# Edge features of layer 1 numbered partition by partition in a four-layer graph network kernel on one Trainium2 core

## The chip, the core and the metric

The kernel is one program on one core of a Trainium2 chip. The core has five engines with queues of their own: TensorE (PE, with its weight loads as PEld), VectorE (DVE), ScalarE (ACT), GpSimd (POOL) and SyncE (SP), and 16 DMA engines that they share. SP and ACT issue plain DMAs (queues q1 and q10 in the profile), GpSimd issues indirect ones (q0). The metric is the device time of one execution in microseconds; less is better.

## The reference

A graph of 6250 nodes with 128 features and 206250 directed edges, sorted by destination, goes through four layers. Each layer takes `h = relu(layernorm(x))`, works on it along the edges, and adds the result to `x`. The change touches layer 1, whose sum over the edges takes in 128 features of every edge:

```python
src = jnp.concatenate([_s, _d, _loop])
dst = jnp.concatenate([_d, _s, _loop])
_o = jnp.argsort(dst, stable=True)

h = jnp.maximum(_layernorm(x, axis=-1), 0.0)
x = x + _L1_gnn_ref(h, edge_attr_128, src, dst, W1, b1, W2, b2)

def _L1_gnn_ref(node_feat, edge_feat, src, dst, W1, b1, W2, b2):
    m = node_feat[src] + edge_feat
    neigh = jax.ops.segment_sum(m, dst, num_segments=node_feat.shape[0])
    h = 2.0 * node_feat + neigh
    h = h @ W1 + b1
    h = jnp.where(h > 0, h, 0.01 * h)
    return h @ W2 + b2
```

Layer 0 is attention over the edges, layer 2 a sum of `h` over the edges with two batch norms, layer 3 a sum of `h[src]` weighted by `edge_weight`.

## The kernel before

The nodes stand in 49 tiles of 128. Sums over edges are made dense: a table `counts[t]` in memory holds, for node tile `t`, how many edges run between each of its 128 nodes and every other node, as 128 x 6272 numbers in f16, and a layer multiplies such tiles with `h`. The program is a row of stages, each a block that ends when all engines have come to its end; a stage can't start before the slowest engine of the one before has drained.

**The weights of layer 3** go into a dense matrix by scatter: 1612 indirect DMAs of GpSimd, each adding 128 numbers of 4 bytes to memory. `scatter_weights` (L395) spreads them over the stages by the table `SHARES`: 414 in the stage of layer 1 named "in". Scatter `n` first waits for the landing of scatter `n - 4` (L402), so four are in flight at most.

**`count_stage`** (L471) makes the count tables. GpSimd clears the matrix of layer 3 with 50 large DMAs; VectorE compares keys (L605, L613), TensorE multiplies (L679), ScalarE copies the result (L714), and SP stores a tile (L560). Beside that SP loads, one tile a time, the packed rows (destination and source in one number) of the 36 x 128 = 4608 edges from the tile's first edge on (L556), into `rows_f`. Edge `k * 128 + e` of the tile stands in row `t % 3 * 36 + k`, column `t // 3 * 128 + e`: 36 runs of 512 B. After the last tile VectorE takes the destination out of them (L624), subtracts the tile's first node (L625; the shift of every row and group is made at L617 to L622), and counts those inside the tile for a check that the windows hold all edges (L633 to L642). TensorE turns the keys, 17 pieces of 108 x 128 (L690), and ScalarE copies them to `feature_keys` (L722), where column `t // 3 * 108 + t % 3 * 36 + k` has the keys of slot `k` of tile `t`, edge `e` on partition `e`.

**`dense_in_stage`** (L762) is the edge sum of layer 1. For each tile, TensorE multiplies the count tile with `h` in three bf16 parts, 49 products of 128 x 384 (L808), and then adds the edge features: for each of 36 slots VectorE makes a 128 x 128 matrix of zeros and ones from the keys (L841), and TensorE multiplies it with the slot's 128 rows of features in fp32 (L815). Four buffers hold the features of one tile, nine slots each, and ACT's queue loads them:

```python
act.dma_start(loads[h], edge_features[bass.ds(at + h * part * P, part * P), :]
              .rearrange("(k e) f -> e k f", e=P)).then_inc(features_loaded[h], 16)
```

A quarter's load waits until the products of the same quarter of the tile before are done (`hot_used`, L795). SP loads the count tile of tile `t` (L786) into one of two buffers when the products of tile `t - 2` are done. VectorE merges the two sums of a tile (L827 to L831) while the next is under way. GpSimd issues its 414 scatters beside all of this.

Of the kernel before, what the change touches and what calls it, by code (L numbers as in the profile page):

```python
# [33 lines left out]
ROWS_F = 3 * FEATURE_SLOTS  # L34
GROUPS_F = -(-HI // 3)
# [435 lines left out]
def count_stage(nc, c):  # L471
# [11 lines left out]
    rows_f = take(GROUPS_F * P).bitcast(I32)  # L483
    off_f = take(GROUPS_F * P)
# [8 lines left out]
    first_i, first_f, fq, term = (column[:, k:k + 1] for k in range(4))  # L493
    first_i = first_i.bitcast(I32)
# [3 lines left out]
    shift_f = take(GROUPS_F)  # L498
    group_i = take(GROUPS_F).bitcast(I32)
# [13 lines left out]
    with semaphores(nc, "c_") as sem:  # L513
        blocks_gathered = [sem(f"blocks_gathered{q}") for q in range(4)]
        features_loaded, rows_cleared, iotas_made = sem("features_loaded"), sem("rows_cleared"), sem("iotas_made")
# [3 lines left out]
        f_made, f_turned, f_copied = sem("f_made"), sem("f_turned"), sem("f_copied")  # L519
        counts_made, summed, eps_spread, iotas_read = sem("counts_made"), sem("summed"), sem("eps_spread"), sem("iotas_read")  # L520
        starts_stored, starts_back = sem("starts_stored"), sem("starts_back")
        with nc.Block() as block:
            @block.gpsimd
            def _(pool):
# [5 lines left out]
                nc.gpsimd.iota(first_i, [[1, 1]], base=0, channel_multiplier=1).then_inc(iotas_made, 1)  # L530
                nc.gpsimd.iota(group_i, [[1, GROUPS_F]], base=0, channel_multiplier=0).then_inc(iotas_made, 1)
# [5 lines left out]
                nc.gpsimd.memset(rows_f[:, (GROUPS_F - 1) * P:], FAR_NODE * 8192).then_inc(rows_cleared, 1)  # L537
# [9 lines left out]
            def _(sp):  # L547
# [17 lines left out]
            def _(dve):  # L565
# [22 lines left out]
                dve.wait_ge(iotas_made, 4 + SLOTS_B)  # L588
# [64 lines left out]
            def _(pe):  # L653
# [31 lines left out]
                for j in range(0, GROUPS_F, per_bank):  # L685
                    bank = c.psum[6 + j // per_bank % 2]
                    if j // per_bank >= 2:
                        pe.wait_ge(f_copied, j // per_bank - 1)
# [898 lines left out]
```

## Time and profile before

| | us |
|---|---|
| median of 3 runs | 4563.82 (4562.47 to 4565.82) |
| the profiled execution, its own time | 4559.5 |
| its span in the trace | 4557.7 |
| TensorE busy | 3696.9 (81%) |
| VectorE busy | 2266.2 (50%) |
| ScalarE busy | 1142.6 (25%) |
| GpSimd busy | 2614.3 (57%) |
| `count_stage`, from its first DMA to the start of the next stage | 45 to 680 |
| `dense_in_stage` | 2292 to 3093 |

Shares of busy time are means over some thirty stages with different limits. A change to two stages is read from what ends last in each of these, and from what stands on each engine at a stage's end. The profile names a queue beside each DMA row, and an engine's idle time stands in the row that follows it, with what ended it.

### The profile page before, as it was taken

How to read it: one execution, taken by the hardware profiler on the slowest of the kernel's cores; microseconds unless marked ns; L12 is line 12 of the kernel's file. 1: busy time of each engine (PE TensorE's matmuls, PEld its weight loads, DVE VectorE, ACT ScalarE, POOL GpSimd, SP SyncE). 2: the span in 40 equal slices, each digit the busy share in tenths (PEclk: the TensorE clock that was granted, in tenths of full speed). 3: DMA queues.
4: the chain of work that ended last, by engine and by line, in shares of the span. 5: the costliest groups of instructions: out<-in, count | busy, mean ns of one | idle time of the engine just before them, and what ended most of it. 6: DMA issues, size and time to landing. Idle time of an engine off the chain costs nothing. (4 is left out here: it accounts for less than half of the span.)

```text
span 4557.7 us, 65781 instructions
## 1 busy us (share of the span) xinstructions
PE 3696.9 (81%) x25023; PEld 2829.7 (62%) x25023; DVE 2266.2 (50%) x6910; ACT 1142.6 (25%) x1394; POOL 2614.3 (57%) x1712
## 2 busy tenths in 40 slices
PE   4777762999999999995389999994588972099997
PEld 3555541777777777774268888882244531099997
DVE  7999993666666666663545555554111024000000
ACT  2555542554555455542300000002100002000000
POOL 2000006877888788774778878886788857600000
PEclk8999996999999999997689999997799986599998
DMA  7999967677667766774289999991799961477774
GB/s 275 407 407 402 400 277 171 123 133 126 116 117 132 128 118 117 130 127 110 29 235 250 252 249 250 249 231 3 122 169 165 168 101 1 89 310 301 290 297 158
DMA packets 1212082, 881.10 MB, mean 193 GB/s; under 512 B 870134, under 2 KB 1156569, under 8 KB 1186426
## 3 DMA queue, kind: packets, MB, share of 16 engines
q1 hardware_dynamic: 696098, 507.18, 39.8%
q0 software_dynamic: 259984, 163.39, 20.4%
q10 hardware_dynamic: 255688, 206.33, 14.7%
q8 instruction: 201, 3.29, 0.3%
q14 instruction: 111, 0.91, 0.1%
HBM read 445.68 MB, written 273.68 MB: 158 GB/s over the span
## 5 line engine op out<-in xcount | busy, mean ns | idle before, releaser
L403 POOL DMA_INDIRECT dense_weights<-edge_w,place x1612 | 2522.7, 1565 | 712.1 <-issue 437.1
L1201 DVE TENSOR_TENSOR arena<-ps,arena 128x512 f32<-128x512 f32 (+1 forms) x637 | 420.4, 660 | 474.4 <-PE ps L1110 471.7
L441 PE MATMUL ps<-arena 128*128 128x128 f32 x4802 | 537.9, 276 | 138.0 <-DMA arena<-dense_weights 138.0
L1100 PE MATMUL ps<-arena 128*128 128x512 f32 (+1 forms) x1274 | 615.3, 573 | 38.4 <-DVE maxima L1183 35.2
L1121 PE MATMUL ps<-arena 128*128 128x129 f32 x4802 | 632.7, 275 | 0.3 <-DVE arena L1201 0.3
L441 PEld LDWEIGHTS ps<-arena 128*128 128x128 f32 x4802 | 537.7, 192 | 138.2 <-DMA arena<-dense_weights 138.2
L1121 PEld LDWEIGHTS ps<-arena 128*128 128x128 f32 x4802 | 582.4, 191 | 1.6 <-issue 0.5
L679 PE MATMUL ps<-arena 128*128 128x294 f16 (+5 forms) x2744 | 441.6, 298 | 154.1 <-DVE arena L613 153.0
L887 PE MATMUL ps<-arena 128*128 128x384 bf16 x2401 | 429.3, 335 | 120.9 <-DMA arena<-edge_counts 95.0
L841 DVE TENSOR_SCALAR arena<-node_numbers,feature_keys 128x128 f32<-128x128 f32 x1764 | 395.1, 319 | 259.5 <-PE ps L815 247.5
L679 PEld LDWEIGHTS ps<-arena 128*128 128x128 f16 x2744 | 316.7, 144 | 278.9 <-issue 123.7
L1110 PEld LDWEIGHTS ps<-ident,arena 128*128 128x128 f32 x2401 | 298.6, 141 | 279.7 <-issue 261.7
L808 PE MATMUL ps<-arena 128*128 128x384 bf16 x2401 | 399.7, 327 | 77.4 <-DMA arena<-edge_counts 77.4
L613 DVE TENSOR_SCALAR arena<-arena 128x392 f16<-128x392 f16 (+3 forms) x1960 | 459.8, 309 | 0.0
L1165 ACT ACTIVATE arena<-arena,shift 128x512 f32<-128x512 f32 (+1 forms) x637 | 393.2, 683 | 257.2 <-DVE shift L1190 257.2
L1183 DVE CUSTOM_DVE_ANT_0 arena<-ps,arena 128x512 f32<-128x512 f32 (+1 forms) x637 | 413.4, 649 | 59.6 <-ACT arena L1153 55.6
L887 PEld LDWEIGHTS ps<-arena 128*128 128x128 f16 x2401 | 228.8, 100 | 321.3 <-DMA arena<-edge_counts 143.1
L1153 ACT ACTIVATE arena<-arena,far_col 128x1536 bf16<-128x1536 f16 x196 | 311.2, 1591 | 415.8 <-DMA arena<-edge_counts 380.2
L815 PEld LDWEIGHTS ps<-arena 128*128 128x128 f32 x3528 | 400.3, 192 | 3.2
L815 PE MATMUL ps<-arena 128*128 128x128 f32 x3528 | 401.9, 275 | 0.0
L714 ACT ACTIVATE arena<-ps 128x784 f16<-128x784 f32 x392 | 323.0, 824 | 271.7 <-PE ps L679 269.0
L808 PEld LDWEIGHTS ps<-arena 128*128 128x128 f16 x2401 | 235.4, 98 | 228.1 <-DMA arena<-edge_counts 77.6
(245 smaller groups left out, 1814.1 us busy)
## 6 DMA issues: line engine op xcount, KB each, us to landing
dense_weights<-arena POOLq DMA_DIRECT2D x49, 3136.0 KB, 36.7
arena<-edge_counts SPq DMA_DIRECT2D x98, 1568.0 KB
arena<-in_edge_attr_dram ACTq DMA_DIRECT2D x196, 576.0 KB
arena<-dense_weights SPq DMA_DIRECT2D x25, 3136.0 KB
edge_counts<-arena SPq DMA_DIRECT2D x49, 1568.0 KB, 11.4
arena<-dense_weights ACTq DMA_DIRECT2D x24, 3136.0 KB
dense_weights<-edge_w,place POOLq DMA_INDIRECT x1612
h_table<-arena SPq DMA_DIRECT2D x16, 640.0 KB
```

Source lines behind the costliest of these rows:

```text
L403: nc.gpsimd.indirect_dma_start(c.dense_weights[:, :], bass.IndirectOffsetOnAxis(ap=c.place[:, j:j + 1], axis=0), c.weight[:, j:j + 1], Non ...
L441: last = nc.tensor.matmul(c.psum[t % 2][:, 0:D], ring[t % depth][:, h * P:(h + 1) * P], rows3[:, h, :], start=(h == 0), stop=(h == HI - 1))
L613: nc.vector.tensor_scalar(hot[n % HOT][:, 0:HI * WIDTH[k]], pattern[:, start_of[k]:start_of[k + 1]], hi_keys[:, q, k, b:b + 1], None, ALU. ...
L679: last = nc.tensor.matmul(banks[b % 3][:, d0:d1, 0:HI], low, spread[:, d0 - FIRST_D[k]:d1 - FIRST_D[k], :], start=(k == opens[e]), stop=(k ...
L808: last = nc.tensor.matmul(dense[:, 0:3 * D], count_tiles[t % 2][:, h, :], c.h_parts[:, h, :, :], start=(h == 0), stop=(h == HI - 1))
L815: last = nc.tensor.matmul(feats[:, 0:D], hots[m % HOT_F], loads[k // part][:, k % part, :], start=(k == 0), stop=(k == FEATURE_SLOTS - 1)) ...
L841: nc.vector.tensor_scalar(hots[m % HOT_F], c.node_f[:, :], c.feature_keys[:, col:col + 1], None, ALU.is_equal).then_inc(hot_ready, 1)
L887: last = nc.tensor.matmul(c.psum[k % 8][:, 0:3 * D], ring[n % depth][:, q, :], c.h_parts[:, t, :, :], start=(t == 0), stop=(t == HI - 1))
L1100: nc.tensor.matmul(ps_score[n % 3][:, 0:m * P], queries[:, t * P:(t + 1) * P], c.ht[:, a * P:(a + m) * P], start=True, stop=True).then_inc ...
L1121: last = nc.tensor.matmul(ps_sum[t % 2][:, 0:D + 1], turned[n % 4][:, q, :], h_rows[:, a + q, :], start=(a + q == 0), stop=(a + q == HI - 1))
L1183: nc.vector.tensor_tensor_reduce(out=score[:, a * P:(a + m) * P], in0=ps_score[n % 3][:, 0:m * P], in1=c.mask_tiles[t % 2][:, a:a + m, :]. ...
L1201: nc.vector.tensor_tensor(turned[n % 4][:, 0:m, :], ps_turn[n % 3][:, 0:m * P].rearrange("p (h d) -> p h d", d=P), c.count_tiles[t % 2][:, ...
```

## The change

The 4608 edges of a tile are numbered another way: edge `p * 36 + k` of the tile is slot `k` on partition `p`. The features of one partition's nine slots of a quarter then lie in one run of 9 x 512 = 4608 B. The edge rows load as 128 runs of 36 numbers (144 B), with partitions and slots already where `feature_keys` wants them, so that VectorE's subtraction writes to `feature_keys` itself; the turns, the copies and the shifts by row fall away.

```diff
-    rows_f = take(GROUPS_F * P).bitcast(I32)
-    off_f = take(GROUPS_F * P)
+    rows_f = take(HI * FEATURE_SLOTS).bitcast(I32)
+    off_f = c.feature_keys[:, :]
...
-                nc.gpsimd.iota(first_i, [[1, 1]], base=0, channel_multiplier=1).then_inc(iotas_made, 1)
-                nc.gpsimd.iota(group_i, [[1, GROUPS_F]], base=0, channel_multiplier=0).then_inc(iotas_made, 1)
+                nc.gpsimd.iota(first_node_i, [[P, HI]], base=0, channel_multiplier=0).then_inc(iotas_made, 1)
...
-                nc.gpsimd.memset(rows_f[:, (GROUPS_F - 1) * P:], FAR_NODE * 8192).then_inc(rows_cleared, 1)
...
-                sp.wait_ge(rows_cleared, 1)
                 sp.wait_ge(starts_back, 16)
...
-                    row = t % 3 * FEATURE_SLOTS
-                    sp.dma_start(rows_f[row:row + FEATURE_SLOTS, t // 3 * P:(t // 3 + 1) * P],
-                                 c.packed[bass.ds(at, FEATURE_SLOTS * P)].rearrange("(k e) -> k e", e=P)
+                    sp.dma_start(rows_f[:, t * FEATURE_SLOTS:(t + 1) * FEATURE_SLOTS],
+                                 c.packed[bass.ds(at, FEATURE_SLOTS * P)].rearrange("(p k) -> p k", k=FEATURE_SLOTS)
                                  ).then_inc(features_loaded, 16)
...
-                nc.vector.tensor_copy(first_f, first_i)
-                link(nc.vector.tensor_copy(shift_f, group_i))
-                nc.vector.tensor_scalar(fq, first_f, float(FEATURE_SLOTS), float(P), ALU.is_ge, ALU.mult)
-                link(nc.vector.tensor_scalar(term, first_f, float(2 * FEATURE_SLOTS), float(P), ALU.is_ge, ALU.mult))
-                link(nc.vector.tensor_tensor(fq, fq, term, ALU.add))
-                link(nc.vector.tensor_scalar(shift_f, shift_f, float(3 * P), fq, ALU.mult, ALU.add))
+                link(nc.vector.tensor_copy(first_node, first_node_i))
                 dve.wait_ge(features_loaded, 16 * HI)
...
-                    for g in range(j, min(j + per_bank, GROUPS_F)):
-                        last = nc.tensor.transpose(bank[:, (g - j) * ROWS_F:(g - j + 1) * ROWS_F],
-                                                   off_f[0:ROWS_F, g * P:(g + 1) * P], c.ident[0:ROWS_F, 0:ROWS_F])
-                    last.then_inc(f_turned, 1)
...
-                    act.wait_ge(f_turned, j // per_bank + 1)
-                    nc.scalar.activation(c.feature_keys[:, j * ROWS_F:j * ROWS_F + n],
-                                         c.psum[6 + j // per_bank % 2][:, 0:n], ACT.Copy).then_inc(f_copied, 1)
...
-                        act.dma_start(loads[h], edge_features[bass.ds(at + h * part * P, part * P), :]
-                                      .rearrange("(k e) f -> e k f", e=P)).then_inc(features_loaded[h], 16)
+                        act.dma_start(loads[h], edge_features[bass.ds(at, FEATURE_SLOTS * P), :]
+                                      .rearrange("(e k) f -> e k f", k=FEATURE_SLOTS)[:, h * part:(h + 1) * part, :]).then_inc(features_loaded[h], 16)
...
-                        col = t // 3 * ROWS_F + t % 3 * FEATURE_SLOTS + k
+                        col = t * FEATURE_SLOTS + k
```

What stands on VectorE at the end of `count_stage`, between the last key comparison and TensorE's two closing products; `arena` is the scratch memory, L624 and L625 make the keys, L633 to L642 count. Before:

```order
L617 CAST arena<-arena 128x1
L618 CAST arena<-arena 128x17
L619 TENSOR_SCALAR arena<-arena 128x1
L620 TENSOR_SCALAR arena<-arena 128x1
L621 TENSOR_TENSOR arena<-arena 128x1
L622 TENSOR_SCALAR arena<-arena 128x17
L624 TENSOR_SCALAR arena<-arena 108x2176
L625 TENSOR_TENSOR arena<-arena 108x2176
L629 MEMSET arena 128x2
L633 TENSOR_SCALAR arena<-arena 108x2176
L634 TENSOR_SCALAR arena<-arena 98x2560
L635 SCALAR_TENSOR_TENSOR arena<-arena 108x2176
```

The same place of the changed kernel, whose line numbers are lower since lines above went:

```order
L608 CAST arena<-arena 128x49
L610 TENSOR_SCALAR arena<-arena 128x1764
L611 TENSOR_TENSOR feature_keys<-arena 128x1764
L615 MEMSET arena 128x2
L619 TENSOR_SCALAR arena<-feature_keys 128x1764
L620 TENSOR_SCALAR arena<-arena 98x2560
L621 SCALAR_TENSOR_TENSOR arena<-feature_keys,arena 128x1764
```

Six small operations became one, and those on the edge rows are of 1764 columns on 128 partitions in place of 2176 on 108; the rest keeps its order.

On TensorE at the same stage's end, before:

```order
L679 MATMUL ps<-arena 128x8x49
L679 MATMUL ps<-arena 128x4x49
L690 MATMUL ps<-ident,arena 128x108 x17
L695 MATMUL ps<-arena,ones 128x2
L697 MATMUL ps<-eps_one,ones 128x1
```

and in the changed kernel:

```order
L665 MATMUL ps<-arena 128x7x49
L665 MATMUL ps<-arena 128x8x49
L665 MATMUL ps<-arena 128x4x49
L671 MATMUL ps<-arena,ones 128x2
L673 MATMUL ps<-eps_one,ones 128x1
```

The 17 turns of the keys are gone; the products of the count tiles stand before it as they did.

## Rows read from the trace of the kernel before

**Rows 1.** Windows, `dense_in_stage`: us, busy PE, PEld, DVE, ACT, POOL; PEclk, DMA share, GB/s.
```profile
2291.90:3093.10 801.20, 785.70 (x5929) 631.83 (x5929) 464.27 (x1960) 0.00 (x0) 643.77 (x414) 0.99 0.95 244
```

**Rows 2.** Waits of `dense_in_stage`: who waited for whom, us in total, times, longest.
```profile
PE ps L808 <- DMA arena<-edge_counts: 77.4, 1, 77.4
POOL dense_weights L403 <- DMA dense_weights<-edge_w,place: 43.8, 58, 3.2
```

**Rows 3.** Timeline, TensorE, first tile and last two: start, duration, operation, idle before.
```profile
2298.58 9.66 PE L808 MATMUL ps<-arena 128*128 128x384 bf16 x49 [77.35 <-DMA arena<-edge_counts]
...
3060.07 8.20 PE L815 MATMUL ps<-arena 128*128 128x128 f32 x72
...
3076.07 8.20 PE L815 MATMUL ps<-arena 128*128 128x128 f32 x72
```

**Rows 4.** End of `dense_in_stage`: timeline, and the drains of line 776 (ns).
```profile
3086.63 1.55 POOL L403 DMA_INDIRECT dense_weights<-edge_w,place  x1 [0.30 <-issue]
...
L776 POOLq DRAIN  x1: 10822/10822/10822, 3082.2 to 3082.2; - x1
...
L776 DVEq DRAIN  x1: 17/17/17, 3086.2 to 3086.2; - x1
```

**Rows 5.** DMA queues from 2500 to 2900: packets, MB, share of 16 engines.
```profile
q10 hardware_dynamic: 116800, 58.99, 54.3%
q1 hardware_dynamic: 3600, 40.14, 28.5%
q0 software_dynamic: 29823, 0.12, 14.0%
```

**Rows 6.** DMA queues in `count_stage`, 60 to 600: the clearing writes.
```profile
q0 software_dynamic: 24285, 147.71, 68.6%
```

**Rows 7.** DMA queues from 2298 to 2300, all three with work.
```profile
q1 hardware_dynamic: 63, 0.77, 94.1%
q0 software_dynamic: 64, 0.00, 6.5%
q10 hardware_dynamic: 65, 0.03, 5.5%
```

**Rows 8.** DMA queues from 2711 to 2713, after a count load's issue.
```profile
q1 hardware_dynamic: 62, 0.78, 99.1%
q0 software_dynamic: 60, 0.00, 6.4%
```

**Rows 9.** Timeline: scatters that waited for a landing, and a count load's issue.
```profile
2668.38 1.55 POOL L403 DMA_INDIRECT dense_weights<-edge_w,place  x1 [2.03 <-DMA dense_weights<-edge_w,place]
...
2699.63 1.55 POOL L403 DMA_INDIRECT dense_weights<-edge_w,place  x1 [0.67 <-DMA dense_weights<-edge_w,place]
...
2708.27 0.33 SPq L786 DMA_DIRECT2D arena<-edge_counts  x1
...
2715.40 1.55 POOL L403 DMA_INDIRECT dense_weights<-edge_w,place  x1 [1.18 <-DMA dense_weights<-edge_w,place]
...
2766.31 1.54 POOL L403 DMA_INDIRECT dense_weights<-edge_w,place  x1 [0.54 <-DMA dense_weights<-edge_w,place]
```

**Rows 10.** Timeline of the end of `count_stage`.
```profile
659.29 0.13 DVE L617 CAST arena<-arena 128x1 f32<-128x1 int32 x1
659.35 0.15 DVE L618 CAST arena<-arena 128x17 f32<-128x17 int32 x1
...
660.25 1.29 DVE L624 TENSOR_SCALAR arena<-arena 108x2176 int32<-108x2176 int32 x1
660.61 0.35 SPq L560 DMA_DIRECT2D edge_counts<-arena  x1
661.58 2.42 DVE L625 TENSOR_TENSOR arena<-arena 108x2176 f32<-108x2176 int32 x1
...
674.65 2.81 DVE L642 TENSOR_REDUCE arena<-arena 98x1 f32<-98x2560 f32 x1
...
680.78 1.68 POOL L403 DMA_INDIRECT dense_weights<-edge_w,place  x1 [53.89 <-PEq L339]
```

**Rows 11.** Head of `count_stage` on GpSimd: one of its nine fills of numbers.
```profile
50.79 0.17 POOL L531 IOTA arena<- 128x17 int32 x1
```

More of the change, by code:

```diff
@@ L492, in count_stage @@
     column = take(64)
-    first_i, first_f, fq, term = (column[:, k:k + 1] for k in range(4))
-    first_i = first_i.bitcast(I32)
     counts, flags = column[:, 12:14], column[:, 16:20]
@@ L497, in count_stage @@
     bases = column[0:QUARTER, 24:24 + 4 * SLOTS_B].rearrange("p (k q) -> p k q", q=4)
-    shift_f = take(GROUPS_F)
-    group_i = take(GROUPS_F).bitcast(I32)
+    first_node, first_node_i = take(HI), take(HI).bitcast(I32)
     hot = [take(HI * max(WIDTH) // 2).bitcast(F16) for _ in range(HOT)]
@@ L514, in count_stage @@
         blocks_gathered = [sem(f"blocks_gathered{q}") for q in range(4)]
[L515 removed]
+        features_loaded, iotas_made = sem("features_loaded"), sem("iotas_made")
         dve_step, keys_made, keys_turned, keys_copied = sem("dve_step"), sem("keys_made"), sem("keys_turned"), sem("keys_copied")
@@ L518, in count_stage @@
         stored = [sem(f"stored{k}") for k in range(TILES_B)]
-        f_made, f_turned, f_copied = sem("f_made"), sem("f_turned"), sem("f_copied")
+        f_made = sem("f_made")
         counts_made, summed, eps_spread, iotas_read = sem("counts_made"), sem("summed"), sem("eps_spread"), sem("iotas_read")
@@ L586, in make_keys @@
                     last.then_inc(keys_made, 1)
-                dve.wait_ge(iotas_made, 4 + SLOTS_B)
+                dve.wait_ge(iotas_made, 3 + SLOTS_B)
                 for k in range(SLOTS_B):
@@ L630, in _ @@
                 dve.wait_ge(f_made, 1)
-                inside_b, inside_f = rows_b.bitcast(F32), rows_f[0:ROWS_F, :].bitcast(F32)
+                inside_b, inside_f = rows_b.bitcast(F32), rows_f.bitcast(F32)
                 by_slot = lambda x, k: x.rearrange("p (q k e) -> p q k e", q=4, k=SLOTS_B)[:, :, k, :]
-                nc.vector.tensor_scalar(inside_f, off_f[0:ROWS_F, :], 0.0, None, ALU.is_ge)
+                nc.vector.tensor_scalar(inside_f, off_f, 0.0, None, ALU.is_ge)
                 link(nc.vector.tensor_scalar(inside_b, off_b, -0.25, None, ALU.is_gt))
-                nc.vector.scalar_tensor_tensor(out=inside_f, in0=off_f[0:ROWS_F, :], scalar=float(P), in1=inside_f,
+                nc.vector.scalar_tensor_tensor(out=inside_f, in0=off_f, scalar=float(P), in1=inside_f,
                                                op0=ALU.is_lt, op1=ALU.mult)
@@ L640, in _ @@
                 link(last)
-                nc.vector.tensor_reduce(counts[0:ROWS_F, 1:2], inside_f, AX.X, ALU.add)
+                nc.vector.tensor_reduce(counts[:, 1:2], inside_f, AX.X, ALU.add)
                 nc.vector.tensor_reduce(counts[0:QUARTER, 0:1], inside_b, AX.X, ALU.add).then_inc(counts_made, 1)
@@ L682, in _ @@
                         n += 1
-                pe.wait_ge(f_made, 1)
-                per_bank = 512 // ROWS_F
[L685 to L688, printed above, removed]
-                    for g in range(j, min(j + per_bank, GROUPS_F)):
-                        last = nc.tensor.transpose(bank[:, (g - j) * ROWS_F:(g - j + 1) * ROWS_F],
-                                                   off_f[0:ROWS_F, g * P:(g + 1) * P], c.ident[0:ROWS_F, 0:ROWS_F])
-                    last.then_inc(f_turned, 1)
                 pe.wait_ge(counts_made, 1)
@@ L717, in _ @@
                         copy_keys(q + 1)
-                per_bank = 512 // ROWS_F
-                for j in range(0, GROUPS_F, per_bank):
-                    n = (min(j + per_bank, GROUPS_F) - j) * ROWS_F
-                    act.wait_ge(f_turned, j // per_bank + 1)
-                    nc.scalar.activation(c.feature_keys[:, j * ROWS_F:j * ROWS_F + n],
-                                         c.psum[6 + j // per_bank % 2][:, 0:n], ACT.Copy).then_inc(f_copied, 1)
 def split_stage(nc, c, name):
@@ L1459, in gnn_program @@
         c.starts = sb("starts", [1, 2 * BLOCKS], I32)
-        c.feature_keys = sb("feature_keys", [P, GROUPS_F * ROWS_F])
+        c.feature_keys = sb("feature_keys", [P, HI * FEATURE_SLOTS])
         c.node_f = sb("node_numbers", [P, P])
```

10 lines of the change are left out of this document (4 added, 6 removed).

## The prediction

> **What bounds the kernel now.** I read the times first, then the page's slices, then the one stage that loads the edge features (`dense_in_stage`, 801 us of the span [rows 1]). One row over its whole length says what matters: TensorE is busy 785.7 of 801.2 us at a granted clock of 0.99, while the DMA engines stand at a share of 0.95. Both look full. The waits decide which one is: in the whole stage TensorE waits once for a DMA, and that is the idle time before the stage's first product [rows 2]. The timeline then shows a fixed beat: the 36 fp32 products of the feature slots (72 passes) take 8.20 us and come again after 16.0 us (3060.07, 3076.07), and the 49 products of the count tile fill what is between [rows 3]. 49 x 16.0 = 784 us, which is the stage. Nobody waits for a feature load. So the loads that the change makes better are not what the stage waits for; faster features alone give TensorE nothing.
>
> The second reading is the stage's end [rows 4]. VectorE is through with its last merge at 3086.2, when its drain is done at once. GpSimd's last scatter of weights starts at 3086.63, and its drain, which began at 3082.2 and took 10.82 us, ends at 3093.0. The stage ends with GpSimd, 6.8 us after everyone else. GpSimd issues 414 scatters there at a beat of 1.855 us (1.55 of work and 0.30 of issue), and may have four in flight; in 58 places it waited for a landing, 43.8 us in all [rows 2]. Each of these has the usual 0.30 in it, so 43.8 - 58 x 0.30 = 26.4 us lie above the beat. Check: 2291.9 + 413 x 1.855 + 26.4 = 3084.4, and the last one started at 3086.63. So what this change does to the stage goes through **the landing of scatters**, not through TensorE.
>
> **The change part by part.**
>
> *The feature loads.* Per tile the ACT queue moves 4608 runs of 512 B now, 512 runs of 4608 B then; bytes and number of DMAs stay. The rows give the cost of a packet at both ends. On the ACT queue (q10) 116800 packets took 54.3% of 16 x 400 us: 29.8 ns for 505 B, 17 B/ns. On the SP queue (q1) 3600 packets took 28.5%: 507 ns for 11.2 KB, 22 B/ns [rows 5]. Packets of 6 KB in the count stage took 68.6% of 16 x 540 us for 147.7 MB, 25 B/ns [rows 6]. So 4608 B cost 185 to 209 ns; I take 195, near the 6 KB row, the nearest in size. A tile's features then take 32 x 0.195 = 6.2 us of each engine in place of 288 x 0.0298 = 8.6 us, and the share falls by 2.4 of 16 us, from about 0.97 to 0.82. This lies wholly under the 16.0 us beat of TensorE: 0 us by itself. If that cover went, 2.4 us a tile would be its worth.
>
> The Trainium skill (*DMA: Bandwidth & Descriptors*, Specifications) says that 512 B is the least transfer for line rate. By that the packets of before are already as good as any, the DMA share would stay at 0.97 and the whole of this part would be void. The rows here show 17 against 22 to 25 B/ns, so the trace does not agree, and I go by the rows; either way the term in the sum is 0.
>
> *What it does to the scatters.* A scatter puts 144 packets of 4 B on q0, nine for each engine. Rows of a two-microsecond piece in which all three queues had work show 63, 65 and 64 packets [rows 7]: the engines serve the queues in turn, one packet each. So a scatter's nine packets wait for nine packets of whoever else is there. A piece that begins 2.7 us after a count load's issue shows who that is at first: only the count load, 62 packets of q1, 60 of q0 and none of q10 [rows 8]. The features come behind it. The waits of GpSimd come mostly at one place of the beat [rows 9]: 2668.38, 2699.63, 2715.40, that is 7 to 8 us after the issue of a count load, which comes every 16.0 us like the beat (2708.27 for the last of them), and what is waited for is the scatter issued four earlier, about when that load is. It was served within the count load's piece, where no feature packet was. So most of the 26.4 us belong to the count load and stay. Bounds for the rest: from below all 26.4 us go, but VectorE's end caps what that is worth at 6.8 us; from above each beat has one scatter in the way of feature packets that now hold the engine for 195 ns in place of 30: 9 x 0.165 = 1.5 us, 49 times, 73 us, all of it seen, since GpSimd is last. I take what is nearest to the waits, the piece of rows 8 that rows 9 point to: no feature packet there, so **0 us**, with both ends kept for the range.
>
> *The first tile.* TensorE starts at 2298.58, when count tile 0 has landed [rows 3]. Around that time feature packets are already in turn with it, 65 in two microseconds, four per engine [rows 7]; each will be 165 ns longer, together 0.66 us, of which I take 0.5 for TensorE and VectorE (0 to 1.5, the upper end with nine). It does not move GpSimd's end, and only lowers the cap from 6.8 to 6.3.
>
> *The key part of the count stage.* VectorE is last there: GpSimd had been idle for 53.9 us when the next stage began, the last store of counts was issued at 660.61 and such stores land in 11.4 us by the profile's list of DMA issues (672.0), VectorE's reduce ends at 677.46 [rows 10]. So its chain counts in full. Six small operations between 659.29 and 660.25 (0.96 us) become one conversion of 49 columns; the one of 17 columns took 0.15, so I take 0.2 with its wait: -0.76. Two operations of 1.29 us and three of 2.42 (one row of each kind stands) go from 2176 to 1764 columns, a factor of 0.81: -2 x 0.245 - 3 x 0.46 = -1.87 if all of it is proportional, -1.7 with a fixed 0.15 each. The 17 turns on TensorE and the five copies on ScalarE ran beside VectorE's chain, whose counting starts without them (L633): 0. At the head VectorE waits for GpSimd's nine fills of numbers, of which one goes; such a one took 0.17 us, partly over the next [rows 11]: -0.1. The loads of edge rows become 128 runs of 144 B in place of 36 of 512 B; nobody waits for them until the end of the stage, and the last is issued ahead of the last tile's eight evacuations, some 10 us before the first use at 660.25 [rows 10]: 0. SP no longer waits for the fill that is dropped: 0. Sum of this stage: **-2.6 us** (-2.3 to -2.8).
>
> *The sum.* 4559.5 (the profiled execution) - 2.6 + 0 = 4556.9. The median of the three runs lies 4.3 above that execution, so the forecast is 4563.8 - 2.6 = **4561.2 us**. A change of 0.2% (9.1 us) is about what a measurement of this kernel can tell from none.
>
> **The rivals.**
>
> *Waits vanish.* The lower DMA share lets the scatters land in time. For it: 2.4 us of every 16 come free, and some waits lie elsewhere in the beat, such as that at 2766.31 [rows 9]. Against it: the other rows there, served beside the count load alone. Then GpSimd ends before VectorE and the stage gives its cap: -2.6 - 6.3 = -8.9, **4554.9**. It cannot give more by this way, as TensorE's beat stands.
>
> *Longer packets hold the scatters up (the slower side).* While the count load runs, q0 gets 60 packets in two microseconds [rows 8], one scatter in 4.8 us, and GpSimd issues 2.6 in that time; so one and a half are pending when the features begin, and from now on their packets take turns with 195 ns in place of 30. A scatter has 4 x 1.855 = 7.42 us to land; the waits of rows 9 are scatters that went over that by 0.2 to 1.7 already, so there is no margin for those just behind. It decides from the point where a beat loses more than it gains: a third of the full price, 0.5 us a beat, is 25 us; the full price 73. Middle: +25 - 2.6, **4586**. In favour: the one-for-one service of rows 7, and that GpSimd is last, so any added wait is seen at once. Against: features occupy the engines for 6.2 instead of 8.6 us, so fewer scatters meet them at all, and the many that come late in the beat land sooner. The same page of the Trainium skill (Queues, rings and completion order) says that an engine goes round its queues by whole packets of some nine to seventeen descriptors. By that a scatter's nine would pass in one turn behind one part's nine, 9 x 0.195 = 1.8 us, which is this rival's full price again; rows 7 show turns of one.
>
> *It does not do what it says.* The runs stay at 512 B, or the row loads delay a store. Then only the count stage's -2.6 is left, or nothing: 4561 to 4564, which can't be told from the forecast by time.
>
> **How the numbers follow.** Forecast as it stands (stage unchanged within -5 and +9): 0.50. Waits vanish: 0.20. Longer packets hold the scatters: 0.26. Not as it says: 0.04. The range is to leave out 0.2: it takes in the cap at 4554.9, less 1.5 for the spread of the runs (4553.5), and goes up to +25 with its own doubt, 4588; what lies above is half of the third case's upper part and little else. Faster by over 0.2% means under 4554.7, right at the cap: about half of that case, 0.11. Slower by over 0.2% means over 4572.9: nearly all of the hold-up case, 0.27. Within: 0.62.
>
> **What would show it right or wrong.** In the profile after: 25088 data packets on q10 in the stage, each near 195 ns, and a DMA share near 0.82. TensorE's beat of 16.0 us unchanged, with no wait for a DMA but the first; if a later one shows, the first reading is wrong. GpSimd's waits for its own landings near 44 us and its drain the last to end: the forecast. Waits near 17 us and VectorE's merge last: waits vanish. Waits of 60 and more, and the stage longer by the difference: packets hold the scatters up. In the count stage five operations of 1764 columns near 1.1 and 2.0 us. The forecast is also wrong if something that I took as fixed is not: GpSimd's own 1.55 us for a scatter, or the 6.4 us from its last scatter to the end of its drain (3086.63 to 3093.0), whose make-up no row shows.

## The result and the profile after

| | before | changed |
|---|---|---|
| median of 6 runs, us | 4563.15 (4559.56 to 4565.82) | 4581.11 (4571.40 to 4586.17) |
| the profiled execution, us | 4559.5 | 4571.4 |
| its `dense_in_stage`, us | 801.2 | 815.9 |

The ratio is 1.0039 with a 95% interval of 1.0026 to 1.0052: the change makes the kernel slower by 18 us, where 4561.2 us had been forecast, too little below the kernel before to be told from no change. The profiled execution is the fastest of its six (the others 4579.5 to 4586.2), so the two traces show 11.9 of the 18 us; experiment 5 has a second trace of the same program.

The stage in question over its whole length, as in [rows 1] (us, busy PE, PEld, DVE, ACT, POOL; granted TensorE clock, DMA share, GB/s):

```profile
2287.90:3103.80 815.90, 786.78 (x5929) 632.24 (x5929) 464.18 (x1960) 0.00 (x0) 643.62 (x414) 0.98 0.79 240
```

TensorE's work is what it was (785.7), the DMA share fell from 0.95 to 0.79, and the stage is 14.7 us longer. The waits, as in [rows 2]:

```profile
POOL dense_weights L401 <- issue: 111.1, 365, 0.3
PE ps L778 <- DMA arena<-edge_counts: 77.4, 1, 77.4
POOL dense_weights L401 <- DMA dense_weights<-edge_w,place: 55.6, 48, 4.0
```

TensorE still waits once. GpSimd waited 48 times for a landing, 55.6 - 48 x 0.30 = 41.2 us above its beat, where it was 26.4: 14.8 more, which is the whole of the stage's 14.7. The timeline of TensorE's last two tiles (as [rows 3]) and of GpSimd's end (as [rows 4]), with the drains of the stage in nanoseconds:

```profile
3057.45 8.20 PE L785 MATMUL ps<-arena 128*128 128x128 f32 x72
...
3073.45 8.20 PE L785 MATMUL ps<-arena 128*128 128x128 f32 x72
```

```profile
3097.39 1.55 POOL L401 DMA_INDIRECT dense_weights<-edge_w,place  x1 [0.30 <-issue]
```

```profile
L746 DVEq DRAIN  x1: 17/17/17, 3083.6 to 3083.6; - x1
L746 POOLq DRAIN  x1: 10812/10812/10812, 3092.9 to 3092.9; - x1
```

The beat of 16.0 us stands. VectorE is through at 3083.6, GpSimd's drain ends at 3103.8: the lead over GpSimd was 6.8 us and is 20.2. The queues from 2500 to 2900, as in [rows 5]:

```profile
q10 hardware_dynamic: 14400, 58.99, 37.8%
q1 hardware_dynamic: 3599, 40.13, 28.1%
q0 software_dynamic: 29232, 0.12, 14.8%
```

Of the 14400 packets of q10, 1600 are the signals that end its 100 DMAs (16 each); the rest are 12800 of 4608 B. They took 37.8% of 6400 engine-us: 189 ns each. And the end of the count stage on VectorE (as [rows 10]):

```profile
658.12 0.18 DVE L608 CAST arena<-arena 128x49 f32<-128x49 int32 x1
658.33 1.08 DVE L610 TENSOR_SCALAR arena<-arena 128x1764 int32<-128x1764 int32 x1
659.44 2.00 DVE L611 TENSOR_TENSOR feature_keys<-arena 128x1764 f32<-128x1764 int32 x1
...
671.01 2.81 DVE L628 TENSOR_REDUCE arena<-arena 98x1 f32<-98x2560 f32 x1
...
677.11 1.68 POOL L401 DMA_INDIRECT dense_weights<-edge_w,place  x1 [50.99 <-PEq L337]
```

From the first small operation to the end of the reduce there were 18.2 us (659.29 to 677.46), now 15.7 (658.12 to 673.82): -2.5. The next stage starts 3.7 us earlier (680.78, now 677.11); the remaining 1.2 us were gained ahead of 658.12. The account of the two profiled executions is -3.7 to there, +14.7 in `dense_in_stage`, and about +0.9 in all other stages: 11.9.

### Where a scatter's packets are served

The prediction had read one two-microsecond piece after a count load's issue, 2711 to 2713, with 60 packets of q0 in it [rows 8]. That piece is an exception. These are the same views of the kernel before in the two beats around it, each 2 to 4 us after a count load's issue, 2694.3 to 2696.3 and then 2726.3 to 2728.3, with no row for q0 in either:

```profile
q1 hardware_dynamic: 59, 0.74, 91.5%
...
q1 hardware_dynamic: 55, 0.69, 90.8%
```

And 5 to 7 us after the issue, 2697.3 to 2699.3:

```profile
q10 hardware_dynamic: 665, 0.34, 62.2%
q1 hardware_dynamic: 29, 0.16, 21.1%
q0 software_dynamic: 244, 0.00, 19.1%
```

In the changed kernel 5 to 7 us after the issue, 2694.6 to 2696.6:

```profile
q10 hardware_dynamic: 119, 0.53, 70.0%
q1 hardware_dynamic: 32, 0.20, 25.1%
q0 software_dynamic: 188, 0.00, 14.6%
```

Of eight beats in a row, 2662 to 2779, the kernel before shows packets of q0 in the earlier piece in three (16, 48 and 5) and in the later piece in all eight (144 to 266). Over 44 beats the mean numbers of packets in each microsecond say the same for both kernels (counted from the traces' records, us 2 being from 2 to 3 us after a count load's issue; q1 is the count load, q10 the features):

```
                      us 2    3    4    5    6    7
before    q1            27   31   32   29    4    0
          q10            0    0    0  139  570  616
          q0             5    7   12  114   93  101
changed   q1            27   32   33   28    3    0
          q10            0    0    0   32   85   83
          q0             2    2    6  108   83   98
```

So scatters issued after a count load hardly get a packet while it runs. They are served when it is through, and then the feature packets are there. How many of their packets are served in a microsecond hardly depends on the length of the features' packets: 93 and 101 beside some 600 short ones, 83 and 98 beside 85 long ones.

What that does to landings is worked out from the trace's records, as a mean over 43 tiles: us from a scatter's issue to the last of its landings, by the us at which it was issued after the count load's issue (e1 is experiment 1, and so on). In the last two columns, landings above 7.4 us (four beats of 1.855) among scatters issued in us 0 to 4, and in us 14 and 15 (117 to 124 and 41 to 47 scatters in each row).

```
                        us 0   1    2    3    4    7    8   11   14   15   late 0-4  late 14-15
before                  6.6  6.8  6.5  7.2  6.8  6.5  6.6  4.4  5.6  7.6      7         23
changed                 7.7  7.4  7.2  7.1  6.5  6.0  5.0  3.0  3.8  7.8     40         13
changed, again (e5)     7.8  8.0  7.3  7.9  6.4  6.0  5.1  3.2  5.6  8.4     56         27
features 512 B (e1)     6.6  6.7  6.5  7.1  6.7  6.4  6.2  4.4  5.9  7.7      8         28
features 1536 B (e6)    6.9  6.8  6.3  6.7  6.1  6.2  5.7  3.4  5.2  7.9      9         25
features later (e3)     6.5  5.9  5.4  6.0  5.4  7.0  6.0  4.0  4.8  7.6      1         18
count in pieces (e4)    8.2  8.2  8.1  7.9  7.8  6.7  5.5  3.5  3.4  6.5    105          6
pieces, 512 B (e7)      7.2  6.8  7.0  7.1  7.1  6.6  6.6  5.0  3.4  6.4     14          5
```

Before, scatters of us 0 to 4 land after 6.5 to 7.2 us, just inside the 7.4 that GpSimd allows. With 4608 B packets those of us 0 come at 7.7 and go over; those of us 7 to 14 land up to 1.8 us sooner, which gives little, since hardly anyone waited for them.

A scatter signals 16 times (its semaphore rises by 16), and has landed with the last of them. For those of us 0 to 4 with all 16 on record (113 to 115 a trace) the first signal came 5.4 us after the issue, the eighth 5.9 and the last 6.7 in the kernel before; in the changed one 5.3, 5.8 and 7.2, in its second trace (experiment 5) 5.4, 5.8 and 7.4. So beside long packets the whole scatter isn't later, but the last of its 16 signals is.

GpSimd's waits above its beat, in us over the stage, by the us after a count load's issue at which the scatter that was waited for had been issued (worked out from the same records, without waits under 0.05 us; what is missing to the first column lies elsewhere in the beat or at the first two tiles):

```
                        all   us 0-4  us 14, 15
before                  26.2     1.9       18.7
before, again (e9)      26.6     2.5       19.4
changed                 41.1    20.5       16.7
changed, again (e5)     54.3    10.9       39.3
features 512 B (e1)     30.0     0.8       24.3
features 1536 B (e6)    29.3     4.0       22.0
features later (e3)     27.1     0.4       15.7
count in pieces (e4)    57.0    47.2        7.2
pieces, 512 B (e7)      15.2    10.9        2.2
before, pieces (e10)    16.7    11.0        2.9
```

In the first trace of the changed kernel all of the increase stands on scatters issued in us 0 to 4. In its second trace most of it stands on those issued in the last two us ahead of a load.

### The profile page after: what moved, and what is told of

It is laid out like the page before. It is cut to its first block and busy times, and to the rows that moved or that the text cites. A ratio compares the mean times of both kernels' runs of the same rounds, so it can differ in the third digit from the quotient of the medians.

```text
span 4569.6 us, 65734 instructions
## 1 busy us (share of the span) xinstructions
PE 3694.7 (81%) x25006; PEld 2829.8 (62%) x25006; DVE 2263.2 (50%) x6905; ACT 1140.1 (25%) x1389; POOL 2615.5 (57%) x1710
```

## The experiments

The kernels of a group ran on one chip beside runs of the kernel before on that chip, and ratios are to these runs: 4575.22 us (29 runs) for experiments 1 to 4, 4580.17 (15) for 5 to 8, 4563.10 (23) for 9 to 11. The ratios stand as they were recorded with their intervals; the quotient of two medians differs from them by up to 0.0011. "Stage" is `dense_in_stage` of the profiled execution, "waits" are GpSimd's waits for landings less 0.30 us each.

### 1: the change with features in 512 B runs again

Two spare columns behind each slot in the buffers part the runs; numbering, order and count stage stay changed.

```diff
-    loads = [c.work[:, k * part * D:(k + 1) * part * D].rearrange("p (k f) -> p k f", f=D) for k in range(4)]
+    run = 1
+    wide = part // run * (run * D + 2)
+    loads = [c.work[:, k * wide:(k + 1) * wide].rearrange("p (q f) -> p q f", f=run * D + 2) for k in range(4)]
...
```

The rest of the edit makes the load and the products use this layout.

> One part undone: the changed kernel, but each slot's features land with two spare columns behind them, so that the feature loads move in runs of 512 B again (1152 runs a quarter); numbering, keys and count stage stay as changed. Theory A (4608 B packets behind the count load hold up scatters, and GpSimd ends the stage of layer 1): GpSimd's waits above its beat there go back from 41 us to about 26, the stage from 815.9 to about 801, and the time is before minus what the count stage gives, 3 to 4 us: ratio 0.999, about 4560. Rival B (the new order of edges or keys itself, or the count stage, costs the time): it stays at about 4581, ratio 1.004.

Measured: 4572.04 us, ratio 0.9996 (0.9987 to 1.0004). The stage, its wait row, and q10 from 2500 to 2900:

```profile
2296.40:3101.30 804.90, 786.72 (x5929) 632.31 (x5929) 464.14 (x1960) 0.00 (x0) 643.73 (x414) 0.99 0.96 243
```

```profile
POOL dense_weights L401 <- DMA dense_weights<-edge_w,place: 43.5, 45, 3.6
```

```profile
q10 hardware_dynamic: 116889, 59.03, 54.1%
```

The packets are short again, the DMA share is back at 0.96, the waits at 43.5 - 13.5 = 30.0 us, and the loss in time is gone. It lies in the main in the length of the packets and not in the numbering, the keys or the other order of the work. The stage stays 3.7 us longer than before, with 3.6 us more of waits; what these come from has no experiment.

### 2: the change with ten scatters fewer in the stage

```diff
-          "in": 414, "a1": 5, "p1": 7, "p2": 7, "b1": 5, "n2": 17, "h2": 11, "out": 250, "a2": 5, "p3": 7, "bn1": 14, "p4": 7,
+          "in": 404, "a1": 5, "p1": 7, "p2": 7, "b1": 5, "n2": 17, "h2": 11, "out": 260, "a2": 5, "p3": 7, "bn1": 14, "p4": 7,
```

> The changed kernel with ten scatters moved from the stage of layer 1 (414 to 404) to that of layer 2 (250 to 260), where GpSimd's drain ended some 19 us before the stage did. Theory A: the stage of layer 1 ends with GpSimd, so it becomes 10 x 1.86 = 18.6 us shorter, unless VectorE's end comes first, and the stage of layer 2 stays: about 4563, ratio 1.000. Rival C (the stage is bound by its loads, and GpSimd's late end only goes with it): no change, 4581, ratio 1.004.

Measured: 4571.89 us, ratio 0.9996 (0.9987 to 1.0004); stage 804.5 us, waits 48.0 us. Ten scatters are 18.6 us of GpSimd. The stage fell by 11.4 against the first trace of the changed kernel, as the waits were 6.8 higher in this execution, and GpSimd (3099.6) is still behind VectorE (3090.7). So GpSimd alone sets the stage's length.

### 3: the change with each feature load one quarter later

```diff
-                            act.wait_ge(hot_used, FEATURE_SLOTS * (t - 1) + part * (h + 1))
+                            act.wait_ge(hot_used, FEATURE_SLOTS * (t - 1) + part * min(h + 2, 4))
```

> The changed kernel, but quarter h of the next tile's features is issued when quarter h+1 of this tile is used (the last one as before), so the first three of the four loads start 2 us later, and the backlog of scatters behind the count load has 2 us without them. Packets and bytes stay. Theory A: waits of the scatters issued in the first microsecond after a count load's issue go; GpSimd's waits above its beat from 41 to 20-28 us, stage 801 or less, ratio 0.996 to 0.999. Rival D (it is the features' mere share of the DMA engines, wherever they stand in the beat): no change, ratio 1.004. TensorE is to have no wait for features in either.

Measured: 4566.94 us, ratio 0.9988 (0.9979 to 0.9996).

```profile
2294.30:3096.30 802.00, 786.30 (x5929) 631.98 (x5929) 463.61 (x1960) 0.00 (x0) 643.62 (x414) 0.99 0.85 244
```

```profile
POOL dense_weights L401 <- DMA dense_weights<-edge_w,place: 41.9, 49, 4.5
```

The packets still have 4608 B, yet the waits are 27.2 us. The table shows why: in the us right after the count load the scatters that had piled up meet fewer feature packets (q0 gets 236 packets in us 5 beside 7 of q10, where the changed kernel has 108 beside 32), and those of us 0 to 4 land in 5.4 to 6.5 us; one is late where 40 were. So a long packet does harm by where it stands, and not by the mere share of the DMA engines that the features take: they move the same bytes in the same packets here.

### 4: the change with the count tile in seven runs of 1792 B

```diff
-    count_tiles = [c.ht[:, k * HI * P // 2:(k + 1) * HI * P // 2].bitcast(F16).rearrange("p (h d) -> p h d", d=P)
+    piece = 7 * P + 16
+    count_tiles = [c.ht[:, k * 7 * piece // 2:(k + 1) * 7 * piece // 2].bitcast(F16).rearrange("p (g w) -> p g w", w=piece)
...
-                    sp.dma_start(count_tiles[t % 2], c.counts[t].rearrange("p (h d) -> p h d", d=P)
+                    sp.dma_start(count_tiles[t % 2][:, :, 0:7 * P], c.counts[t].rearrange("p (g w) -> p g w", w=7 * P)
...
```

> The changed kernel, but a count tile is loaded in seven runs of 1792 B a partition in place of one of 12544 B (seven pieces of the buffer with 32 B between). Bytes stay. If scatters wait packet for packet behind the others' packets, then a scatter's nine wait 9 x 0.07 instead of 9 x 0.5 us behind a count load, the backlog does not form, and GpSimd's waits above its beat go from 41 us to under 10. VectorE then ends the stage: 815.9 - 21 = 795, ratio 0.999 or less (about 4560). If the waits come from the engines being full for some microseconds, whatever the packets, they stay at 41 us, ratio 1.004.

Measured: 4598.48 us, ratio 1.0054 (1.0041 to 1.0067).

```profile
2293.70:3126.80 833.10, 786.55 (x5929) 632.04 (x5929) 465.24 (x1960) 0.00 (x0) 644.79 (x414) 0.97 0.80 235
```

```profile
POOL dense_weights L401 <- DMA dense_weights<-edge_w,place: 81.2, 80, 2.5
```

My expectation missed: the waits went up to 57.2 us instead of down. Shorter count packets did relieve the scatters of us 14 and 15 (6 late), but those of us 0 to 4 now all land at 7.8 to 8.2 us, 105 of them late. A reading that is argued and not shown: seven times as many count packets share the engines with the features, the load takes longer, and what piled up has both in its way. For the first tile it can be seen: TensorE's first product came 13.0 us after the stage's start (2306.72), 6.95 in the changed kernel and 7.9 with pieces beside 512 B (experiment 7). In time the pieces made the changed kernel at most a little slower, as 1.0054 and its own 1.0039 and 1.0040 have overlapping intervals. Whether that comes of the pieces or of the 4608 B beside them was open; experiments 7 and 10 part them.

### 5: the changed kernel again

Unaltered, as the base of experiments 6 to 8 and as a second trace.

> The changed kernel once more, with nothing altered, beside the kernel before on this chip: the base of the three other kernels of this call. Theory A (features of 4608 B behind the count tile make scatters land later than the 4 beats of 1.855 us = 7.4 us that GpSimd allows them): dense_in_stage 815 us, GpSimd's waits above its beat 41 us, ratio to the kernel before 1.003 to 1.005. Rival (the 14.7 us of the first pair of profiles were an accident of one execution or one chip): stage 801 to 805 us, ratio within 0.002 of 1.

Measured: 4601.66 us (4596.03 to 4603.76), ratio 1.0040 (1.0026 to 1.0053).

```profile
2297.70:3127.10 829.40, 786.17 (x5929) 631.98 (x5929) 465.02 (x1960) 0.00 (x0) 644.08 (x414) 0.97 0.78 236
```

```profile
POOL dense_weights L401 <- DMA dense_weights<-edge_w,place: 69.6, 51, 4.2
```

The ratio repeats. The stage is 829.4 us and the waits are 54.3, more than expected (815 and 41), and again the stage moved with the waits (+13.5 and +13.1). What makes one execution of the same program wait 13 us more than another isn't settled. The chip may be a part of it: on this one the kernel before took 4580.17 us, 17 more than on the chips of its two traces, and no trace of it was taken here. So the 28 us by which this stage exceeds the 801.2 of the kernel before compare two chips, while the whole kernel lost 18.0 us by the medians in the first measurement and 21.5 here. In this trace most of the added waits are for scatters of us 14 and 15 (39.3 us, 18.7 before).

### 6: the change with features in runs of 1536 B

As experiment 1, with three slots to a run.

```diff
-    run = 1
+    run = 3
```

> The changed kernel with two spare columns behind every 3 slots of a feature load, so that a packet of it has 1536 B in place of 4608 B; order of work, waits and bytes as in the changed kernel. Theory A says the cost grows with the length of a packet: GpSimd's waits above its beat between the 30 us at 512 B and the 41 us at 4608 B, 30 to 37 us, stage 804 to 811 us, ratio 0.999 to 1.002. Rival, the cost comes from any packet longer than 512 B (it is there in full or not at all): 41 us and 815 us, ratio 1.003 to 1.005.

Measured: 4571.15 us, ratio 0.9974 (0.9965 to 0.9983), against 4601.66 for experiment 5 on the same chip; stage 804.3 us.

```profile
POOL dense_weights L401 <- DMA dense_weights<-edge_w,place: 41.3, 40, 3.6
```

```profile
q10 hardware_dynamic: 40000, 58.99, 41.0%
```

38400 data packets took 41.0% of 6400 us, 68 ns each. Nine of them hold a scatter up for 0.34 us longer than nine of 30 ns: 6.6 + 0.34 = 6.9, as the table has for us 0, and inside 7.4. With 189 ns it is 1.4 us: 8.0 by this sum, 7.7 and 7.8 in the table, outside. So a lengthening by 0.3 us costs nothing here, and one of 1.1 us does; no length between 1536 B and 4608 B was run. The sum takes each of the nine packets to wait for one of the features, which no row shows; it overstates the 1.1 us of the table. At 1536 B the DMA share is 0.84, which keeps two thirds of what the long packets took off it (0.96 to 0.79).

### 7: both, features in 512 B and the count tile in 1792 B

> Both edits at once: the count tile in 7 runs of 1792 B, and the features in runs of 512 B. The count tile in pieces alone (features of 4608 B) had a stage of 833 us and waits of 57 us. Theory P (the pieces cost because 4608 B features now take their turns among short count packets): with features of 512 B the waits are back near 30 us, stage 803 to 808 us, ratio 0.999 to 1.001. Rival Q (the pieces cost by themselves, since seven times as many count packets of 1792 B stand in each engine's way and the first tile comes later): waits over 45 us, stage 818 us or more, ratio 1.003 or more, whatever the features' length.

Measured: 4564.89 us, ratio 0.9956 (0.9943 to 0.9970).

```profile
2298.70:3095.20 796.50, 786.62 (x5929) 632.05 (x5929) 465.61 (x1960) 0.00 (x0) 644.07 (x414) 0.99 0.99 245
```

```profile
POOL dense_weights L401 <- DMA dense_weights<-edge_w,place: 31.6, 54, 1.5
```

Waits of 15.4 us, half of what was expected, and against experiment 4 only the features' runs differ: 57.2. So the pieces cost nothing by themselves; they gain with short feature packets and do not with long ones. The DMA share is 0.99 here and the waits are among the lowest, which shows once more that the share says nothing of who is held up.

### 8: features later, and ten scatters moved

Experiment 3 with "in" 410, "out" 260 and the last such stage ("n3") 52 in place of 414, 250 and 58.

> The changed kernel with each feature load issued one quarter tile later (the edit that brought the stage to 802 us) and with 10 of the scattered pieces moved to the stage before layer 3's output, where GpSimd ends 19 us before the stage does: 4 fewer in dense_in_stage and 6 fewer in the stage whose last 58 scatters run alone. If GpSimd is what ends both stages and its beat is 1.86 us: -4 x 1.86 = -7.4 us in the first, of which 6.8 us can show before VectorE ends it, and -6 x 1.86 = -11.2 us in the last; against the late loads alone (ratio 0.9988) that is 0.995. Rival: the moved scatters push the end of the stage that takes them, and the gain is -7 us or none: ratio 0.997 to 0.999.

Measured: 4554.15 us, ratio 0.9939 (0.9925 to 0.9952). The stage of the features is 795.4 us, and GpSimd's drain in "n3" began at 3951.1 where it began at 3996.6 in experiment 5. That is 45.5 earlier, of which 34.0 come from the features' stage (829.4 to 795.4) and 11.5 from six scatters fewer (6 x 1.86 = 11.2). The stage "out" took ten more for nothing: GpSimd was through at 3722.8, and VectorE ended it at 3725.7.

### 9: the kernel before again

> The kernel before once more, unaltered, for a profile on the chip of this call and for how far one profile of it differs from another: dense_in_stage 801 to 806 us, GpSimd's waits above its beat 26 to 31 us, ratio within 0.001 of 1. Rival: the stage of the kernel before varies between executions as much as the changed kernel's did (815 and 829 us), so that single profiles of it can't carry a comparison.

Measured: 4566.13 us, ratio 1.0000 (0.9991 to 1.0008); stage 801.3 us, waits 41.7 - 15.0 = 26.7 us. Two traces of the kernel before agree within 0.3 us where two of the changed one differ by 13: with short packets the landings keep inside the limit. The two chips were alike, though (the kernel before took 4563.15 and 4563.10 us), and those of the changed kernel's traces were not.

### 10: the kernel before with the count tile in 1792 B

The edit of experiment 4 on the kernel before.

> The kernel before (feature packets of 512 B, slots strided by 128) with the count tile loaded in 7 runs of 1792 B per partition in place of one of 12544 B, nothing else. With the changed order and 512 B features the pieces took the stage to 790.7 us and the waits to 15 us. If the pieces help whenever the features have short packets: stage 788 to 794 us, waits 13 to 20 us, ratio 0.996 to 0.998 (what the pieces alone give, about 10 us). If that gain needs the changed numbering: ratio 0.999 to 1.001, stage 801 us or more.

Measured: 4560.01 us, ratio 0.9992 (0.9984 to 1.0001); the stage, then two of its drains:

```profile
2294.90:3090.70 795.80, 785.94 (x5929) 631.99 (x5929) 464.26 (x1960) 0.00 (x0) 643.73 (x414) 0.99 0.98 246
```

```profile
L777 POOLq DRAIN  x1: 7986/7986/7986, 3078.5 to 3078.5; - x1
...
L777 DVEq DRAIN  x1: 17/17/17, 3090.7 to 3090.7; - x1
```

The waits fell to 37.8 - 21.0 = 16.8 us and the gain is 5.5 us in the stage, not the 10 that I had expected: GpSimd is through at 3086.5, and VectorE's merge at 3090.7 now ends the stage. The time of the whole kernel, 3 us less, is not clear of no change. I had taken GpSimd's end (790.7 us in experiment 7) for the stage's, which was 796.5 there too. The first tile also came later by 1.3 us (7.9 us after the stage's start, 6.6 in experiment 9).

### 11: experiment 7 with ten scatters moved out of the last stage

"out" 260 and "n3" 48 in place of 250 and 58.

> The changed numbering with features in 512 B runs and the count tile in 1792 B runs (ratio 0.9956 in the last call), and with 10 of the 58 scattered pieces of the last such stage, where they run alone, moved to the stage before layer 3's output, where GpSimd ends 19 us ahead. 10 x 1.86 us = 18.6 us off: ratio 0.9956 - 0.0041 = 0.9915. Rival, the stage that takes them now ends with GpSimd and gives half of it back: 0.9935.

Measured: 4537.51 us, ratio 0.9933 (0.9919 to 0.9946), 25.6 us under the kernel before: the best of all. The stage of the features is 796.4 us, as in experiment 7 (796.5). 0.9915 was expected; part of that came of the ratio of experiment 7, on a chip where the kernel before took 17 us more than on this one. By terms, 5 us in this stage, 3.7 in the count stage and 18.6 for ten scatters make 27, and 25.6 were measured.

## Why the prediction was wrong

**What bounds the kernel: right.** TensorE's beat of 16.0 us stands, its only wait for a DMA is the first, and GpSimd's last drain ends the stage. Experiment 2 shows it by taking scatters away.

**Packet cost and share: right.** 189 ns against 195, a share of 0.79 against 0.82, and nothing of it in the time.

**The first tile:** TensorE's first product came 6.95 us after the stage's start (2287.92, 2294.87), before 6.67: +0.3 against +0.5. VectorE's last merge came 1.4 us later after it, 1.1 of that from TensorE's own products (786.78 us, before 785.70). Neither has any weight behind a GpSimd that ends later.

**The term of the scatters: this is the step that failed.** The prediction set "0 us" between bounds of -6.8 and +73, on the ground that the waits belong to "the count load's piece, where no feature packet was". The measured term is +14.7 us in the pair of profiles, and about +28 in the second trace, on another chip. The ground was one piece of two microseconds [rows 8], in which q0 had 60 packets; the neighbouring beats show none to a few. Scatters issued in a count load's time are served after it, among the features. So are the very ones that the prediction saw being waited for: a scatter of us 15 lands after 7.6 us, which is about 7 us behind the next load's issue, and nearly all of that load's packets are through after 6. Those of us 0 to 4 had landed at 6.5 to 7.2 us of 7.4 allowed. The prediction had that margin in its hands: it wrote in the rival that one and a half scatters are pending when the features begin and that there is no margin for those just behind. It then priced the wait that [rows 9] showed, and not the scatters behind it, of which hardly a row showed a wait because they had just landed in time (1.9 of 26.2 us). In the changed kernel they have 20.5 of 41.1 us. In this piece of GpSimd's timeline count loads were issued at 2641.64 and 2657.64, and the waits at 2651.01 and 2666.72 are for the scatters of 2642.71 and 2658.42, one microsecond behind the loads:

```profile
2642.71 1.55 POOL L401 DMA_INDIRECT dense_weights<-edge_w,place  x1 [0.30 <-issue]
...
2648.66 1.54 POOL L401 DMA_INDIRECT dense_weights<-edge_w,place  x1 [0.69 <-DMA dense_weights<-edge_w,place]
2651.01 1.55 POOL L401 DMA_INDIRECT dense_weights<-edge_w,place  x1 [0.80 <-DMA dense_weights<-edge_w,place]
...
2658.42 1.61 POOL L401 DMA_INDIRECT dense_weights<-edge_w,place  x1 [0.30 <-issue]
...
2664.49 1.54 POOL L401 DMA_INDIRECT dense_weights<-edge_w,place  x1 [0.75 <-DMA dense_weights<-edge_w,place]
2666.72 1.55 POOL L401 DMA_INDIRECT dense_weights<-edge_w,place  x1 [0.69 <-DMA dense_weights<-edge_w,place]
```

**Service in turns of one packet: not borne out.** It was read from the 63, 65 and 64 packets of one piece [rows 7]. While a count load runs, q0 gets 2 to 12 packets a microsecond and q1 27 to 33; behind it q0 gets about 93 beside 570 to 616 short feature packets, and about as many beside 85 long ones. By turns of one, every signal of a scatter that shares its time with the features would come 9 x 0.16 = 1.4 us later with the long packets. The eighth of the 16 signals of the scatters of us 0 to 4 comes no later, and the last one 0.5 to 0.7 us later (of us 0 alone 1.1). Why the last suffers and the earlier ones do not stays open.

**The rivals.** *Longer packets hold the scatters up* is what happened, at 4581 where it said 4586: the pending scatters meet the features and land late, and GpSimd's added waits are the stage's added time. How it had one packet hold up another was not borne out, so that its price came near is in part luck. The price was 0.5 us a beat; 14.8 / 49 = 0.30 and 27.9 / 49 = 0.57 in the two traces. Experiments 1, 3 and 6 undo it in three ways (shorter packets, later loads, packets of a third the length), each with the waits back at 27 to 30 us. Its chance of 0.26 was too low; several beats in place of one piece would have raised it. *Waits vanish* was refuted in the same place: late in the beat landings did come sooner, where hardly anyone waited.

**The count stage:** -2.6 forecast. VectorE's chain gave -2.5, term by term as worked out, and the next stage starts 3.7 us earlier. The other 1.2 lie ahead of that chain; 0.1 of them was forecast for the fill that is gone, the rest has no experiment.

**The sum** for the profiled execution was 4556.9 and it took 4571.4: +14.7 from the failed term, -1.1 from the count stage, +0.9 elsewhere. The rest of the distance between the medians is that this execution was the fastest of six. The time lies inside the range, but next to no change was forecast, and the kernel became slower.

## What to carry to other kernels

A transfer that nobody waits for can still cost time by what it does to one that somebody does wait for: price it at the place of the beat where the small ones pile up. The length of its packets times the number that the small DMA needs served was an upper bound here (1.4 us, where the mean of a microsecond's scatters grew by 1.2 at most). A sum of waits does not show how near the others were to waiting; compare the landing times with the limit (here 6.5 to 7.2 of 7.4 us), over many beats and not in one chosen piece. Where the queue of small transfers sets the end, short packets beside it, or long ones kept out of the moments after a big load, are worth more than a low DMA share. Moving its work to a stage with slack gives the whole time of what is moved, as long as that queue ends the stage (ten scatters, 18.6 us).

## What the runs showed of the hardware

- The effect of packet length did not grow with the length from the start: features of 512 B and 1536 B gave waits of 30.0 and 29.3 us, 4608 B gave 41.2 and 54.3. No length between the last two was run.
- Beside packets of 4608 B the eighth of a scatter's 16 signals came no later than beside 512 B (5.8 us after the issue against 5.9, scatters of us 0 to 4), the last one at 7.2 and 7.4 us in place of 6.7.
- Scatters issued by GpSimd get nearly no packets while a count load of 12544 B a partition runs: in five of eight beats q0 had none in the two microseconds 2 to 4 us after the load's issue, q1 55 to 61. With the load in pieces of 1792 B scatters issued just ahead of it landed sooner (us 15: 6.4 and 6.5 us, 7.6 to 8.4 with whole loads), those issued behind it did not (7.2 and 8.2).
- What cutting a large transfer into pieces gave depended on what stood beside it: with features of 512 B the waits went from 26.7 to 16.8 us (experiment 10 against 9), with 4608 B they were 57.2, no less than the 41.2 and 54.3 without pieces.
- Two traces of the changed program, on chips whose times for the kernel before differ by 17 us, differ by 13 us in this stage (815.9 and 829.4); two of the kernel before, on chips with the same time, by 0.1 (801.2 and 801.3). Whether the chip or the landings about their limit make the difference is open.
